# Weight sums on VectorE, 256-token last passes and reordered fillers in a transformer block

**Profiler page.** The page is one execution under the profiler, slowest core; times in us unless marked ns, Lnnn a source line. Parts: engine busy times, 40 slices in busy tenths (PEclk is TensorE's granted clock), DMA queues, the critical chain, the costliest instruction groups (busy, mean ns, idle before and its releaser), DMA issues. The chain is left out here.

```text
span 2636.3 us, 50271 instructions
## 1 busy us (share of the span) xinstructions
PE 2545.4 (97%) x18558; PEld 1362.1 (52%) x18558; DVE 1852.1 (70%) x4871; ACT 1574.9 (60%) x2595; POOL 666.5 (25%) x1308
## 2 busy tenths in 40 slices
PE   8769999999999999999999999999999999999999
PEld 5634554545555454555545455554555545455555
DVE  4777767777685777767677676766767677776862
ACT  5375656647575664756557475665747566475751
POOL 2232221313222131322213122131322213132230
PEclk9579999999999999999999999999999999999999
DMA  5313132131413113131321313122132312314110
GB/s 180 93 45 77 45 77 45 44 79 33 93 33 84 39 46 85 38 88 34 74 52 46 85 37 85 37 62 64 41 81 46 77 45 44 82 31 92 28 39 17
DMA packets 310917, 159.55 MB, mean 61 GB/s; under 512 B 188304, under 2 KB 280464, under 8 KB 310160
## 3 DMA queue, kind: packets, MB, share of 16 engines
q1 hardware_dynamic: 308544, 155.28, 25.0%
q10 hardware_dynamic: 2128, 1.06, 0.2%
HBM read 46.69 MB, written 16.78 MB: 24 GB/s over the span
## 5 line engine op out<-in xcount | busy, mean ns | idle before, releaser
L689 ACT ACTIVATE probs<-trans,small 128x512 f32<-128x512 f32 (+1 forms) x704 | 519.0, 739 | 321.8 <-PE trans L815 305.4
L942 PE MATMUL dense<-w_hi,g_all 128*128 128x512 f16 x2048 | 643.4, 379 | 0.0
L1135 DVE TENSOR_TENSOR pt_lo<-probs,pt_hi 128x512 f16<-128x512 f32 (+1 forms) x704 | 468.4, 666 | 230.3 <-PE value L1015 174.9
L527 POOL TENSOR_SCALAR_AFFINE_SELECT probs<-probs 128x128 f32<-128x128 f32 (+2 forms) x704 | 305.2, 434 | 1040.7 <-ACT probs L689 1038.7
L924 PE MATMUL dense<-h_all,w_hi 128*128 128x512 f16 x1800 | 535.6, 379 | 0.0
L1267 DVE CUSTOM_DVE_ANT_0 score<-score,mask_wide 128x512 f32<-128x512 f32 (+3 forms) x1024 | 483.7, 509 | 67.7 <-PE score L994 67.0
L615 ACT ACTIVATE pt_hi<-probs 128x512 f16<-128x512 f32 (+1 forms) x704 | 410.1, 583 | 43.1 <-POOL probs L527 43.0
L942 PE MATMUL dense<-w_lo,g_all 128*128 128x512 f16 x1024 | 387.9, 379 | 0.0
L924 PE MATMUL dense<-h_all,w_lo 128*128 128x512 f16 x900 | 340.8, 379 | 0.0
L675 ACT ACTIVATE probs<-dense,b,small 128x512 f32<-128x512 f32 x225 | 174.8, 777 | 259.0 <-PE dense L924 258.8
L865 PE MATMUL score<-z_all,w_hi 128*128 128x512 f16 x960 | 288.7, 382 | 11.2 <-DVE rmax L1267 11.2
(11 more groups left out here) (183 smaller groups left out, 3542.0 us busy)
## 6 DMA issues: line engine op xcount, KB each, us to landing
stacks<-g_all SPq DMA_DIRECT2D x360, 128.0 KB, 2.4
xn<-in_x SPq DMA_DIRECT2D x64, 256.0 KB, 2.9
out<-att SPq DMA_DIRECT2D x64, 256.0 KB, 2.2
base<-in_x SPq DMA_DIRECT2D x60, 256.0 KB, 2.9
g_all<-in_L_cond_W SPq DMA_DIRECT2D x4, 2048.0 KB, 10.9
stacks<-w_hi SPq DMA_DIRECT2D x24, 128.0 KB, 2.4
stacks<-max_rows SPq DMA_DIRECT2D x128, 4.0 KB, 1.9
h_all<-row_parts SPq DMA_TRANSPOSE x96, 3.1
```

The costliest lines, as they stand in the source:

```text
L527: pool.affine_select(out=own, in_=own, compare_op=ALU.is_ge, fill=0.0, base=0, pattern=[[0, heads], [1, P]], channel_multiplier=-1).then_i ...
L689: act.activation(probs[:, g % 3, 0:width], trans_ps[g % 2][:, 0:width], ACT.Exp, bias=log_p, scale=exp_scale).then_inc(exp_done, 1)
L942: mm = pe.matmul(ff_bank(t)[:], gsrc[:, j, t * P:(t + 1) * P], wsrc[:, j], start=(n == 0), stop=(n == F_MMS - 1))
L1135: dve.tensor_tensor(pt_lo[:, g % 2, 0:width], probs[:, g % 3, 0:width], pt_hi[:, g % 3, 0:width], ALU.subtract).then_inc(p_low, 1)
```

**Starting point.**

| stretch (us) | TensorE busy | VectorE busy | ScalarE busy | granted TensorE clock |
|---|---|---|---|---|
| whole span | 2545.4 | 1852.1 | 1574.9 | 0.98 |
| 0 to 50 | 50.00 | 20.15 | 22.90 | 1.00 |
| 85 to 110, item 0, score blocks | 25.00 | 16.48 | 1.26 | 0.50 |
| 110 to 160, item 0, attention steps | 25.16 | 39.83 | 41.22 | 0.60 |
| 160 to 215, item 0, attention steps | 39.74 | 44.18 | 41.08 | 0.81 |
| 1200 to 1250, an item in the middle | 48.95 | 39.54 | 35.83 | 1.00 |
| 2525 to 2560, into the last passes | 28.46 | 19.70 | 15.36 | 0.90 |

**Task.**

```python
h = layernorm(x, gamma1, beta1)
Q, K, V = h @ Wq + bq, h @ Wk + bk, h @ Wv + bv        # 16 heads of 32
attn = softmax(where(causal, Q @ K.T / sqrt(32), -inf))
x1 = x + (attn @ V) @ Wo + bo
h2 = layernorm(x1, gamma2, beta2)
x2 = x1 + gelu(h2 @ W1 + b1) @ W2 + b2                 # 2048 hidden channels
out = x + gate * (x2 - x)
```

**Modification.** The beta sums move to VectorE: it adds the four row blocks of each weight, scaled by beta, into one block (`weight_sum`, `w1_sum`), and TensorE only sums that over partitions against a column of ones. The scale of W1 and its high and low halves are made during item 0's projections and score blocks (`w1_setup`, `split_high_1`), no longer in the attention steps. In a step, F and W matmuls now stand ahead of the Q units, and four F matmuls move from steps 21 to 24 to steps 1, 4 and 5. VectorE makes g_hi of hidden tile 15, which ScalarE made. The last item's hidden tiles are made for 256 tokens and then for the other 256.

```diff
-EARLY_T = (TT - 1) * P
-LAST_TURNS = {1: TAIL_CTX, 3: TAIL_W, 8: TAIL_H2}
-LAST_ROWS = {0: TAIL_CTX, 2: TAIL_W, 3: TAIL_ROWS, 4: TAIL_ROWS + 1, 7: TAIL_H2}
+EARLY_T = TT // 2 * P
+LATE_T = T - EARLY_T
+LATE_N = 512 // LATE_T
+LAST_TURNS = {2: TAIL_CTX, 5: TAIL_W, 13: TAIL_H2}
+LAST_ROWS = {1: TAIL_CTX, 4: TAIL_W, 5: TAIL_ROWS, 7: TAIL_ROWS + 1, 12: TAIL_H2}
...
-QUOTA = [6, 5, 4, 4, 3, 3, 3] + [5] * 4 + [6, 5] * 5 + [5] * 9 + [4] * 5 + [5] * 12
+QUOTA = [6, 7, 4, 4, 4, 4, 3] + [5] * 4 + [6, 5] * 5 + [4] * 4 + [5] * 5 + [4] * 5 + [5] * 12
...
-FILLERS = [_units[max(0, s - UNIT_STEP) * UNIT_QUOTA:max(0, s + 1 - UNIT_STEP) * UNIT_QUOTA] +
-           _jobs[sum(QUOTA[:s]):sum(QUOTA[:s + 1])] for s in range(STEPS)]
+FILLERS = [_jobs[sum(QUOTA[:s]):sum(QUOTA[:s + 1])] +
+           _units[max(0, s - UNIT_STEP) * UNIT_QUOTA:max(0, s + 1 - UNIT_STEP) * UNIT_QUOTA] for s in range(STEPS)]
...
-STAT_1 = 0
-SPLIT_1 = {STAT_1 + 2 + n: k for n, k in enumerate(QUARTERS)}
+W1_SUMS = {1: (0, 2), 2: (0, 3), 3: (0, 0), 6: (0, 1), 7: (1, 2), 8: (1, 3), 9: (1, 0), 10: (1, 1)}
+W1_BIAS, STAT_1 = {0: range(0, 4), 1: range(4, 8), 2: range(8, 12), 3: range(12, 16)}, 4
+SPLIT_1 = {8: 2, 10: 3, 12: 0, 14: 1}
...
@@ ScalarE, feed_1: after the GELU of tile j @@
+                    if j == FJ - 1:
+                        return
@@ ScalarE, ahead of item 0's attention @@
             for t in range(TT):
+                if t == 2:
+                    split_high_1(QUARTERS[0])
+                if t == 3:
+                    for k in QUARTERS[1:]:
+                        split_high_1(k)
                 z_rows_high(0, t)
@@ TensorE, feed_last @@
-                pe.wait_ge(*turned(f, ("h2", TT - 2)))
+                pe.wait_ge(*turned(f, ("h2", EARLY_T // P - 1)))
@@ TensorE, attention of item 0, tile j of the score blocks @@
                         ahead(i, j, first)
-                        last = beta_2(ff_ps, j)
-                    last.then_inc(biased, 1)
+                        for b in W1_BIAS.get(j, ()):
+                            pe.wait_ge(w1_summed, DK + DK * (b // (FJ // 2)))
+                            last = pe.matmul(ff_ps[:, b:b + 1], w1_sums[:, b * P:(b + 1) * P], ones[:, 0:1],
+                                             start=True, stop=True, skip_group_check=True)
...
@@ TensorE, start @@
-            item_0_rows((0, 1))
-            pe.wait_ge(cols_in, 16 * COLS)
+            item_0_rows(range(TT))
             for m in range(3):
-                pe.wait_ge(w_in[m], 16)
+                pe.wait_ge(weight_summed, m + 1)
                 for n in range(DK):
-                    for k in range(DK):
-                        last = pe.matmul(value_ps[0][:, m * DK + n:m * DK + n + 1],
-                                         qkvo_stage[:, m, k, n * P:(n + 1) * P], bet1[:, k:k + 1],
-                                         start=(k == 0), stop=(k == DK - 1))
-                if m == 0:
-                    item_0_rows((2, 3))
+                    last = pe.matmul(value_ps[0][:, m * DK + n:m * DK + n + 1], qkv_sums[:, m, n * P:(n + 1) * P],
+                                     ones[:, 0:1], start=True, stop=True, skip_group_check=True)
@@ VectorE, new functions @@
+            def weight_sum(m):
+
+                dve.wait_ge(w_in[m], 16)
+                link(dve.tensor_scalar(qkv_sums[:, m], qkvo_stage[:, m, 0], bet1[:, 0:1], None, ALU.mult))
+                for k in range(1, DK - 1):
+                    link(dve.scalar_tensor_tensor(qkv_sums[:, m], qkvo_stage[:, m, k], bet1[:, k:k + 1],
+                                                  qkv_sums[:, m], ALU.mult, ALU.add))
+                k = DK - 1
+                dve.scalar_tensor_tensor(qkv_sums[:, m], qkvo_stage[:, m, k], bet1[:, k:k + 1], qkv_sums[:, m],
+                                         ALU.mult, ALU.add).then_inc(weight_summed, 1)
+
+            def w1_sum(half, k):
+
+                cols = slice(FF // 2 * half, FF // 2 * (half + 1))
+                n = DK * half + QUARTERS.index(k)
...
+                dve.wait_ge(w1_summed, n)
+                dve.scalar_tensor_tensor(w1_sums[:, cols], w1_stage[:, k, cols], bet2[:, k:k + 1], w1_sums[:, cols],
+                                         ALU.mult, ALU.add).then_inc(w1_summed, 1)
@@ VectorE, hidden_low @@
+                if j == FJ - 1:
+                    dve.wait_ge(gelu_done, FJ * f + j + 1)
+                    dve.tensor_scalar(g_hi[:, j], probs[:, j % 2], scale[:, 4:5], None, ALU.mult).then_inc(g_high, 1)
```

More of the change, by code:

```diff
@@ L157 @@
 SPLIT_2 = {STAT_2 + 2 + n: k for n, k in enumerate(QUARTERS)}
-SQUARE_1 = {5: 2, 7: 3, 9: 0, 11: 1}
+SQUARE_1 = {5: 2, 6: 3, 8: 0, 9: 1}
 _ORDER = [("ctx", TT - 1), ("h2", TT - 1)]
@@ L243, in build @@
         ones = w2_lo[:, FJ - 1, C // 2:].bitcast(F32)
+        qkv_sums = w1_lo[:].rearrange("p k n -> p (k n)").bitcast(F32)[:, 0:3 * C].rearrange("p (m c) -> p m c", m=3)
+        w1_sums = w2_lo[:, 0:FF // C * 2].rearrange("p j c -> p (j c)").bitcast(F32)
         bv_wide = att[:].rearrange("p (k n) -> p k n", k=DK)
@@ L283, in build @@
         biased = sem("biased")
+        weight_summed, w1_summed = sem("weight_summed"), sem("w1_summed")
         stat_part = sem("stat_part")
@@ L455, in _ @@
             sp.dma_start(w1_stage[:, 0:DK // 2], w1_rows[:, 0:DK // 2]).then_inc(w1_in[0], 16)
-            stack_parts(0, 0)
-            stack_parts(0, 1)
             for t in range(2):
@@ L460, in _ @@
                 sp.dma_start(xn[:, t], x_rows[1, t]).then_inc(x_in[t], 16)
+            stack_parts(0, 0)
+            stack_parts(0, 1)
             steps(0, True)
@@ L533, in tail, with power @@
                 inverse_std(TT + 2 * TT * i, 1)
+            def power(k):
+                pool.wait_ge(stat_ready, k - 2)
+                pool.tensor_tensor(pw[:, k:k + 1], stat[:, k:k + 1], c_half[:, 0:1], ALU.pow).then_inc(powered, 1)
             def attention(i, first):
@@ L546, in attention @@
                 inverse_std(n + TT - 1, 0)
+                if first:
+                    power(4)
                 split_max(i, 1)
@@ L553, in attention @@
                         select(i, s)
[L554 to L558, removed]
+                    if first and s == STAT_2 + 1:
+                        power(5)
                     if s - 1 in W_EVAC:
@@ L656, in feed_last @@
                                    bias=b_1[:, j:j + 1], scale=inv_s1).then_inc(gelu_done, 1)
-                for q in range(FJ // TT):
+                for q in range(FJ // LATE_N):
                     act.wait_ge(last_filled, q + 1)
@@ L662, in feed_last @@
                         act.wait_ge(last_low, q - 1)
-                    for n in range(TT):
-                        j, cols = TT * q + n, slice(n * P, (n + 1) * P)
+                    for n in range(LATE_N):
+                        j, cols = LATE_N * q + n, slice(n * LATE_T, (n + 1) * LATE_T)
                         act.activation(probs[:, q % 2, cols], trans_ps[q % 2][:, cols], ACT.Gelu, bias=b_1[:, j:j + 1],
@@ L690, in exps, with split_high_1 @@
                                scale=exp_scale).then_inc(exp_done, 1)
+            def split_high_1(k):
+                act.wait_ge(scaled, 3)
+                act.activation(w1_hi[:, k], w1_stage[:, k], ACT.Copy,
+                               scale=gs[:, 3, k:k + 1]).then_inc(high_split, 1)
             def square_1(k):
@@ L747, in attention @@
                     if first:
[L748 to L752, removed]
                         if s in SQUARE_2:
@@ L901, in feed_last @@
                 pe.wait_ge(att_ready, TT * B)
-                for q in range(FJ // TT):
+                pe.wait_ge(*turned(f, ("h2", TT - 2)))
+                for q in range(FJ // LATE_N):
                     if q >= 2:
-                        pe.wait_ge(last_gelu, TT * (q - 1))
-                    for n in range(TT):
-                        last = hidden(trans_ps[q % 2][:, n * P:(n + 1) * P], TT * q + n, slice(EARLY_T, T))
+                        pe.wait_ge(last_gelu, LATE_N * (q - 1))
+                    for n in range(LATE_N):
+                        last = hidden(trans_ps[q % 2][:, n * LATE_T:(n + 1) * LATE_T], LATE_N * q + n,
+                                      slice(EARLY_T, T))
                     last.then_inc(last_filled, 1)
@@ L1018, in values, with ff_setup @@
                 last.then_inc(used, 1)
[L1020 to L1026, removed]
+            def ff_setup(k):
+                pe.wait_ge(stat_part, k - 2)
+                pe.matmul(ff_ps[:, k:k + 1], ones, stat[:, k:k + 1], start=True, stop=True,
+                          skip_group_check=True).then_inc(summed, 1)
             def attention(i, first):
                 if first:
-                    pe.wait_ge(late_in, 16 * LATE)
-                    for half in w1_in:
-                        pe.wait_ge(half, 16)
                     pe.wait_ge(qkv_low, QKV)
@@ L1035, in attention @@
                         ahead(i, j, first)
```

(79 more changed lines are left out.)

**After the run.** The kernel now needs 2.2% less time.

The kernel takes 2580.69 us (2579.82 to 2582.22) against 2639.24 us; the ratio is 0.9779, with a 95% interval of 0.9765 to 0.9793. That is 58.6 us less, where 35 were forecast. The measured time lies outside the range.

A forecast was written before the change was run, and what follows sets the result against it. The prediction took TensorE to bound the kernel, busy for 2545.4 of 2636.3 us, so only its waits and setup work could go. Its terms summed as 6 + 8 + 2 + 12 + 7 = 35 us, giving 2604 us, range 2593 to 2616.

The forecast's parts named there:

- five savings: Over the whole kernel: start 6, attention steps of item 0 8, its score feed 2, item to item 12, last item 7 us.
- the term for the items in between: From item to item: units behind F and g_hi of tile 15 on VectorE save 12 us of TensorE's waits.
- 12 of those 20 us: Share saved of TensorE's item-to-item waits for row maxima (11.2 us in 15) and ScalarE's exponentials (8.8 us in 16).
- the two waits that it named: Item to item, TensorE waits about 0.75 us for row maxima and about 0.55 us for ScalarE's exponentials.
- Start: Before the first projections: VectorE's sums replace 64 one-column matmuls, ScalarE's squares become the limit; about 6 us less.
- Score blocks of item 0: Score feed loses 64 one-column matmuls but gains the second weight matrix's splits; VectorE becomes the limit; saves about 2 us.
- Attention steps of item 0: Second weight matrix leaves these steps, where splits cost VectorE 9.4 us and TensorE waits for probability tiles; saves 8 us.
- Last passes: Last item: early pass no longer needs third row tile (transpose costs 6.5 us); with the slow clock after, about 7 us.
- The strongest way to a slower kernel: VectorE's added 28 us lies on the path, only last item's 7 and start's 14 us saved: 2646 us; slower chance 0.015.

**Why the prediction was right in its direction and wrong in its size.**

The forecast was 2604 us, 35 us faster, from five savings. Measured were 2580.69 us, 58.6 us faster. **The main cause of the measured outcome is that three waits of TensorE per item are gone, one through each of three small edits.** The edits are the order of the filler matmuls in a step, the four filler matmuls moved from steps 21 to 24 to steps 1, 4 and 5, and g_hi of the last hidden tile made by VectorE. An item in the middle takes 153.48 us instead of 155.74 us. With those three edits alone put back it takes 155.75 us again, and the kernel 2610.91 us: 30.2 of the 58.6 us. The setup in item 0 and the last passes gave the rest.

**The step that failed is the term for the items in between: "12 of those 20 us".** That stretch became 28.4 us shorter. The mechanism was right for the two waits that it named, but one wait was missing from it and the others were mis-sized, in three ways.

- *A third wait was left out.* The forecast added the waits for the row maxima (11.2 us) and for the exponentials (8.8 us). The same view of before also had a wait for the context rows, which the forecast doesn't mention (row below). Of its 15.4 us 8.6 us lie in item 0, and the rest is 0.45 us in every later item. With the four filler matmuls put back in steps 21 to 24 alone, this wait is back in every item and the kernel takes 2588.20 us, 7.5 us more.
- *Each wait is longer than the view says.* In the trace a matmul of 512 columns is drawn 0.38 us long, while the next one starts 0.216 us after it. The drawn end thus hides the first 0.16 us of a pause behind it, and of a pause behind a narrower matmul about as much. In one item of before, the three pauses that are listed with 0.67, 0.56 and 0.45 us cost 0.83, 0.72 and 0.61 us, measured from start to start less the usual spacing. That is 2.16 us together, of the 2.26 us by which an item became shorter. With g_hi of the last hidden tile put back on ScalarE alone, the kernel takes 2593.28 us, 12.6 us more, though no matmul is listed as waiting for the exponentials; only the weight loads are, 8.5 us in 15 times.
- *A discount without grounds.* Of the 20 us, 12 were taken, and no reason was given for leaving out the other 8. All three waits are gone whole, and what came in their place is small: 4.6 us of waits for a transposed row tile in the whole span.

The row of before on the context rows, for the whole span (us in total, times, longest):

```profile
PE value L1013 <- DVE ctx_rows L1279: 15.4, 18, 3.4
```

These are the three pauses of one item in the timeline of before:

```profile
1066.44 0.40 PE L815 MATMUL trans<-stacks 98*128 98x128 f16 x4 [0.56 <-ACT probs L689]
...
1073.34 0.19 PE L1013 MATMUL value<-v_all,pt_hi 128*128 128x66 f16 x1 [0.45 <-DVE ctx_rows L1279]
...
1101.05 0.59 PE L865 MATMUL score<-z_all,w_hi 128*128 128x512 f16 x2 [0.67 <-DVE rmax L1267]
```

The Trainium skill's page "Perfetto Trace Analysis" says under "Tensor Engine Instruction (MATMUL, LD_WEIGHTS)" that the profiler estimates the end of a matmul from its size and a memory delay instead of observing it. This trace is in keeping with that: at a spacing of 0.216 us, a drawn length of 0.38 us can't be the time for which a matmul keeps the next one from starting.

**The other terms, one by one.**

- *Start, forecast 6 us: near, by a somewhat different path.* The forecast had ScalarE's squares, which ended at 27.07 us before, become the limit. The squares themselves ended at 24.26 us, VectorE's last sum at 24.39 us, and the bias step waited for the matmuls behind that sum. It came 6.05 us earlier and the first projection 4.95 us earlier. The "64 one-column matmuls" of the forecast are 64 records of the trace: the program's f32 matmuls stand there as two records each, so they are 32 matmuls.
- *Score blocks of item 0, forecast 2 us: near, by two larger effects.* VectorE did become the limit, as forecast: TensorE's waits for row maxima there grew from 2.6 to 13.4 us. The blocks became 3.5 us shorter. With the splits of W1 back in the attention steps they are 10.0 us shorter than before, so the rest of the new setup was worth 10.0 us there and the splits cost 6.6 of it. In that rest, the one-column matmuls fell from 26.7 to 5.4 us of busy time; its parts were not tested apart.
- *Attention steps of item 0, forecast 8 us: somewhat low.* The stretch to the first output projection fell from 30.3 to 19.9 us, and moving the splits gave 10.8 us there. The wait for probability tiles, which the forecast named, fell only from 27.3 to 21.5 us; nearly half of it before, 12.9 us, came after 161 us, behind the steps with the W1 splits. Over item 0 as a whole the moved splits are a small gain: with them back in the steps the kernel takes 2584.51 us, 3.8 us more.
- *Last passes, forecast 7 us: near, with the mechanism right.* From the last F matmul to the end it took 98.76 us and now takes 90.66 us, 8.1 us less; with the passes of 384 and 128 tokens put back alone the kernel takes 2590.31 us, 9.6 us more. Of the 8.1 us, 6.7 are the wait, from start to start; the other 1.4 are about what three groups of matmuls at half clock behind it lost (2.83 us for them, against 1.46 us at full clock). After, the granted clock was 1.00 in that place.
- *The strongest way to a slower kernel, VectorE's added work on the path: did not occur.* VectorE's busy time grew from 1852.1 to 1876.3 us, and the items got shorter.

**What to carry to other kernels.**

In a loop that TensorE fills, measure the loop: the distance between the same instruction in two rounds, and the start-to-start pauses inside. A list of the matmuls' idle times leaves out the part of each pause that a drawn matmul covers, and all of it where the pauses are short; read the rows of the weight loads too. Then ask for the waits of a window without the first item before putting a row down to one stage. The count alone doesn't tell: before, the wait for the context rows and the wait for the probability tiles both came 18 times, and from 225 to 2440 us the first was there in every item (6.3 us) and the second not at all. Where a wait comes in every round, a little ready work put in front of the waiting instruction can take it away whole, as it did here for the row maxima (filler matmuls ahead of the projection units) and the context rows (four filler matmuls moved to early steps). The third wait went by giving one hidden tile's work to another engine.

**What the runs showed of the hardware that was not expected.**

A one-column f32 matmul with a new 128x128 weight tile is far from free. At the start of before, 32 of them (64 records) took 13.65 us, 0.43 us each, as long as two f16 matmuls of 512 columns. They also took no longer at half clock: four of them (eight records) are drawn with 1.71 us in item 0's score blocks, where the granted clock was 0.50, and with 1.86 us at the start of after, where it was 1.00. Narrow f16 passes, on the other hand, lost little to their size: the last item's 192 matmuls of 128 columns took 10.72 us in the chain of before (0.056 us each), and the 192 of 256 columns 20.96 us in that of after (0.109 us each).

```profile
86.09 1.71 PE L1058 MATMUL dense<-bet,g_all 128*128 128x1 f32 x8
```

```profile
2580.88 10.72 PE trans L884 x192
```

```profile
2514.06 20.96 PE trans L901 x192
```
